# Four more of VectorE's pair sums, read from PSUM, with a ring of their own and a new order of all engines

**Profiler page.** How to read it: one execution, slowest core, us unless ns; L and a number is a source line. 1 busy time by engine, 2 the same in 40 slices (tenths; PEclk the granted TensorE clock), 3 DMA queues, 4 the chain that set the end, 5 groups by cost and what they waited for, 6 DMA issues and landing times.

```text
span 138.5 us, 4151 instructions; the slowest of 8 cores (136.1 to 138.5 us)
## 1 busy us (share of the span) xinstructions
PE 125.4 (91%) x1525; PEld 103.7 (75%) x1525; DVE 105.7 (76%) x455; ACT 94.6 (68%) x186; POOL 90.1 (65%) x103
## 2 busy tenths in 40 slices
PE   7698979999998988999898999989999799989892
PEld 7585959577866776779797896879798678767672
DVE  1239835897899889697899059998899997746792
ACT  0347193547997999999999999999875540070621
POOL 8226551599999499999999999899967000310110
PEclk9999999999999999999999999999999999995999
DMA  4899800000000000000000000000000000000002
GB/s 42 206 265 308 286 34 5 2 7 0 7 0 5 0 0 7 0 0 5 0 0 2 5 0 0 2 0 0 5 0 0 7 0 0 5 0 0 5 0 76
DMA packets 2611, 4.45 MB, mean 32 GB/s; under 512 B 416, under 2 KB 1824, under 8 KB 2464
## 3 DMA queue, kind: packets, MB, share of 16 engines
q1 hardware_dynamic: 2592, 4.20, 11.0%
HBM read 3.94 MB, written 0.26 MB: 30 GB/s over the span
## 4 chain that ended last, share of the span: by engine, by line
PE 48%; POOL 18%; ACT 17%; issue 9%; DVE 6%; ACTq 0%; POOLq 0%; DVEq 0%
POOL b_sum L1134 12%; ACT b_w L856 6%; ACT b_w L863 5%; PE PE L465 5%; PE PA L315 4%; PE PG L465 3%; PE PE L422 2%; PE PF L465 2%; DVE b_w L1417 2%; POOL rstd L1107 2%; PE PA L564 1%; PE PG L481 1%; PE PA L481 1%; PE PA L465 1%; PE PD L444 1%
## 5 line engine op out<-in xcount | busy, mean ns | idle before, releaser
L1134 POOL TENSOR_TENSOR b_sum<-b_sim 128x1024 f32<-128x1024 f32 x28 | 56.9, 2056 | 3.1 <-ACT b_sim L775 3.1
L1107 POOL TENSOR_TENSOR rstd<-variance,neghalf 128x1 f32<-128x1 f32 x16 | 8.7, 549 | 33.3 <-DVE variance L1301 33.2
L856 ACT ACTIVATE b_w<-b_sum,b_below 128x1024 f32<-128x1024 f32 x20 | 22.7, 1153 | 0.5 <-DVE b_below L1395 0.4
L863 ACT ACTIVATE b_w<-b_w,b_thr 128x1024 f32<-128x1024 f32 x20 | 22.7, 1150 | 0.1
L1417 DVE SCALAR_TENSOR_TENSOR b_w<-b_sum,b_thr 128x1024 f32<-128x1024 f32 x12 | 17.2, 1438 | 1.0 <-issue 1.0
L465 PE MATMUL PE<-const,b_w 128*128 128x128 f32 x96 | 14.9, 277 | 1.0 <-ACT b_w L863 1.0
L465 PEld LDWEIGHTS PE<-const,b_w 128*128 128x128 f32 x96 | 10.9, 141 | 2.7 <-ACT b_w L863 1.8
L315 PE MATMUL PA<-ones 128*128 128x128 f32 x56 | 9.0, 319 | 1.0 <-POOL ones L1072 1.0
L465 PE MATMUL PG<-const,b_w 128*128 128x128 f32 x64 | 9.7, 274 | 0.0
L315 PEld LDWEIGHTS PA<-ones 128*128 128x128 f32 x56 | 8.5, 234 | 1.0 <-POOL ones L1072 1.0
L465 PEld LDWEIGHTS PG<-const,b_w 128*128 128x128 f32 x64 | 7.4, 141 | 0.6 <-issue 0.6
(11 more groups left out here) (470 smaller groups left out, 449.9 us busy)
## 6 DMA issues: line engine op xcount, KB each, us to landing
router_then_late<-router_dram SPq DMA_DIRECT2D x1, 1280.0 KB, 9.8
down_t<-down_dram SPq DMA_DIRECT2D x1, 512.0 KB, 8.4
up_sb<-up_dram SPq DMA_DIRECT2D x1, 512.0 KB, 9.2
wt<-w_last_dram SPq DMA_DIRECT2D x1, 320.0 KB, 7.8
const<-table_dram SPq DMA_DIRECT2D x1, 258.0 KB, 5.4
wt<-w_qk_dram SPq DMA_DIRECT2D x1, 256.0 KB, 4.7
out_dram<-router_then_late SPq DMA_DIRECT2D x4, 64.0 KB, 1.6
a_x<-x_dram SPq DMA_DIRECT2D x1, 192.0 KB, 5.3
```

The lines of the kernel that those rows point to most:

```text
L856: act.activation(b_w[:, n % WEIGHTS_HELD, :], b_sum[:, n % SUMS_HELD, :, :].rearrange("p i j -> p (i j)"), ACT.Prelu, bias=b_below[:, t, p ...
L863: act.activation(b_w[:, n % WEIGHTS_HELD, :], b_w[:, n % WEIGHTS_HELD, :], ACT.Relu, bias=b_thr[:, t, place(h):place(h) + 1]).then_inc(S[" ...
L1107: pool.tensor_tensor(rstd[:, i, t:t + 1], variance[:, i, t, 0, 0:1], neghalf[:, :], ALU.pow)\
L1134: pool.tensor_tensor(b_sum[:, n % SUMS_HELD, :, :], b_sim[:, t, 2 * h, :].unsqueeze(2).to_broadcast([P, NKEY, NKEY]), b_sim[:, t, 2 * h + ...
```

**Old kernel.**

- time, 3 runs: 139.17 us (138.73 to 139.79)
- the profiled execution: 140.24 us; span 138.5 us on its slowest core
- PE matmul busy: 125.4 us, 91%
- VectorE (DVE) busy: 105.7 us, 76%
- ScalarE (ACT) busy: 94.6 us, 68%
- GpSimd (POOL) busy: 90.1 us, 65%
- chain that ended last, by engine: PE 48%, POOL 18%, ACT 17%, issue 9%, DVE 6%
- largest line of that chain: POOL b_sum L1134, 12%

**Reference program.**

```python
x = x + xattn_0(layernorm(x), ctx)            # stage a: 16 heads of 8, rotary, softmax
x = x + expert_ffn(layernorm(x))              # stage b, below
x = x + xattn_1(layernorm(x), ctx)            # stage c: heads with key strides 1, 2, 4, 8
x = x + int8_matmul(layernorm(x), rhs)        # stage d: rows rounded by their largest entry

def expert_ffn(x):                            # 8 heads, 32 keys on each of two sides, top 16
    q = (rms(x) * norm_w @ wq).reshape(B, T, 8, 2, 128)
    sim = einsum('bthpd,hkpd->pbthk', q, keys)
    # top 16 of the 32 x 32 sums sim[0][i] + sim[1][j] of each head
    hidden = gelu(x_norm . expert_down[idx]) * relu(final_scores)
    return sum over heads and chosen experts of hidden * expert_up[idx]
```

**Patch.** VectorE makes the sums of heads 3 and 7 of every tile (8 in all) instead of head 7 alone (4). It takes the first of the two operands from the PSUM bank of the similarities, and so waits for the matmul as well as for the copy. Its sums have a ring of four buffers of their own, and GpSimd's ring has nine instead of twelve. The work of every engine stands in a new order, and the PSUM banks are dealt out anew.

```diff
-SUMS_HELD, WEIGHTS_HELD = 12, 6
+SUMS_HELD, VECTOR_SUMS_HELD, WEIGHTS_HELD = 9, 4, 6
-SUMS_BY_VECTOR = ((0, 7), (1, 7), (2, 7), (3, 7))
+SUMS_BY_VECTOR = ((0, 3), (0, 7), (1, 3), (1, 7), (2, 3), (2, 7), (3, 3), (3, 7))

+def sums_of(n):
+    of_vector = (n // EH, n % EH) in SUMS_BY_VECTOR
+    return [m for m in range(4 * EH) if ((m // EH, m % EH) in SUMS_BY_VECTOR) == of_vector], \
+        VECTOR_SUMS_HELD if of_vector else SUMS_HELD
+def slot(n):
+    those, held = sums_of(n)
+    return those.index(n) % held + (SUMS_HELD if held == VECTOR_SUMS_HELD else 0)
+def in_slot_before(n):
+    those, held = sums_of(n)
+    k = those.index(n) - held
+    return those[k] if k >= 0 else None

             def vector_sums(t, h):
                 n = EH * t + h
+                dve.wait_ge(S["b_simmm"], t + 1)
                 dve.wait_ge(S["b_sim_ready"], t + 1)
-                if n >= SUMS_HELD:
-                    sums_read(dve, n - SUMS_HELD)
+                if in_slot_before(n) is not None:
+                    sums_read(dve, in_slot_before(n))
                 dve.tensor_tensor(
-                    b_sum[:, n % SUMS_HELD, :, :],
-                    b_sim[:, t, 2 * h, :].unsqueeze(2).to_broadcast([P, NKEY, NKEY]),
+                    b_sum[:, slot(n), :, :],
+                    at("similar", t)[:, 2 * h * NKEY:(2 * h + 1) * NKEY].unsqueeze(2).to_broadcast([P, NKEY, NKEY]),
                     b_sim[:, t, 2 * h + 1, :].unsqueeze(1).to_broadcast([P, NKEY, NKEY]),
                     ALU.add).then_inc(S["b_sum_by_vector"], 1)
```

Of the new orders, what bears on these sums (TensorE's waits for them; VectorE's order in tile 3; GpSimd's last sums):

```diff
 TensorE
-            similarities(2, ("a_exp", 15))
+            similarities(2, ("b_sum_by_vector", 4))
-            feed_forward(1, ("b_cg_ready", 3))
+            feed_forward(1, ("b_sum_by_vector", 6))
-            scores_c(1, 0)
+            scores_c(1, 0, ("b_sum_by_vector", 8))
 VectorE
             statistics(1, "c")
+            vector_sums(3, 3)
             top_first(3)
-            vector_weights(2, 3)
+            largest_c(0, 0)
             top_rest(3)
+            vector_sums(3, 7)
...
             vector_weights(3, 4)
-            vector_sums(3, 7)
             vector_weights(3, 6)
             vector_weights(3, 7)
 GpSimd
-            pair_sums(3, 1)
             pair_sums(3, 2)
-            pair_sums(3, 3)
             pair_sums(3, 4)
             pair_sums(3, 5)
             root(2, "c")
```

More of the change, by code:

```diff
@@ L77 @@
 HOMES = {
[L78 to L85, removed]
+    "key_weights": "B", "turned_keys": "A", "bias": "F", "rhs": "H", "rows_a": "AADE", "proj_a": "FBBF",
+    "values_a": "FAFB", "scores_a0": "AEDF", "scores_a1": "BHHH", "scores_a2": "EGGG", "scores_a3": "DCEA",
+    "weights_a0": "CDED", "weights_a1": "FBHE", "weights_a2": "GFDH", "weights_a3": "HCBA", "heads_a": "DCBE",
+    "out_a": "BDCE", "rows_b": "EHCC", "similar": "AFFC", "hidden0": "DDHB", "hidden1": "AAGG", "sums0": "GGEA",
+    "sums1": "BBFC", "ffn": "DFEH", "rows_c": "ADFG", "queries_c": "DDGD", "keys_c": "GBFH", "values_c": "CHAD",
+    "scores_c0": "DCGH", "scores_c1": "HDFG", "weights_c0": "CHFD", "weights_c1": "HCBB", "weights_c2": "BFAG",
+    "weights_c3": "AAEH", "maxima_a": "EHGB", "maxima_c": "HCGF", "heads_c": "BDAB", "out_c": "HCFC",
+    "rows_d": "EAAA", "product_d": "HEBH",
 }
@@ L590, in _ @@
             pe.wait_ge(S["ones_ready"], 1)
-            warm(11, "A")
+            warm(4, "A")
+            warm(7, "A")
             rows_a(0)
-            warm(1, "A")
+            warm(1, "B")
             project_a(0)
-            warm(8, "A")
-            values_a(0)
+            warm(7, "A")
+            values_a(0, ("a_rope_ready", 1))
             scores_a(0)
-            values_a(1, ("a_v_ready", 1))
-            values_a(2)
+            products_a(0, ("a_v_ready", 1))
             rows_a(1, ("a_max", 1))
-            warm(3, "E")
+            values_a(1, ("a_xt_ready", 2))
+            turn_maxima_a(0)
             project_a(1)
-            turn_maxima_a(0)
-            products_a(0, ("a_v_ready", 2))
             shifts_a(0)
-            rows_a(2)
-            values_c(0)
+            key_weights(("a_rope_ready", 2))
             weigh_a(0, 0)
@@ L611, in _ @@
             weigh_a(0, 3)
[L612 to L615, removed]
+            scores_a(1)
+            warm(1, "F")
+            output_a(0, ("sim_copied", 1))
             turn_key_weights()
-            project_a(2, ("a_xt_ready", 4))
-            scores_a(1)
+            rows_a(2)
+            values_a(2)
+            project_a(2)
             rows_b(0)
-            warm(2, "B")
+            output_bias(("a_v_ready", 3))
@@ L621, in _ @@
+            keys_c(0, ("a_max", 7))
             similarities(0)
-            project_a(3, ("a_max", 5))
+            rows_a(3)
             turn_maxima_a(1)
-            products_a(1)
+            products_a(1, ("bias_ready", 1))
             shifts_a(1)
[L626 to L629, removed]
+            scores_a(2, ("a_exp", 5))
+            values_a(3, ("a_exp", 6))
+            weigh_a(1, 0, ("a_exp", 8))
@@ L630, in _ @@
+            project_a(3)
+            keys_c(1, ("a_v_ready", 4))
+            turn_maxima_a(2)
             weigh_a(1, 1)
+            keys_c(2, ("a_rope_ready", 4))
+            products_a(2, ("c_kbd_ready", 2))
+            shifts_a(2)
             weigh_a(1, 2)
-            turn_maxima_a(2, ("c_kbd_ready", 1))
             weigh_a(1, 3)
[L634 to L638, removed]
@@ L639, in _ @@
-            weigh_a(2, 0)
+            scores_a(3, ("a_exp", 10))
+            weigh_a(2, 0, ("a_exp", 12))
             weigh_a(2, 1)
-            scores_a(3, ("x1_ready", 2))
+            output_a(1)
             weigh_a(2, 2)
-            warm(1, "G")
-            hidden(0, 1)
[L645 to L652, removed]
@@ new lines, in _ @@
+            warm(3, "C")
+            rows_b(1, ("a_max", 14))
+            output_a(2)
+            turn_maxima_a(3)
+            similarities(1)
+            products_a(3)
+            shifts_a(3)
+            experts(0, 0)
+            experts(0, 1)
+            rows_b(2, ("x1_ready", 3))
+            experts(0, 2)
+            hidden(0, 0, ("a_exp", 13))
+            experts(0, 3)
+            similarities(2, ("b_sum_by_vector", 4))
+            weigh_a(3, 0)
+            weigh_a(3, 1)
+            weigh_a(3, 2)
@@ L668, in _ @@
+            weigh_a(3, 3)
+            hidden(0, 1)
             experts(0, 4)
-            values_c(2, ("b_sim_ready", 3))
+            values_c(0)
+            turn_rhs()
             experts(0, 5)
+            experts(0, 6)
+            hidden(1, 0)
+            experts(0, 7)
+            output_a(3, ("a_ot_ready", 4))
+            feed_forward(0, ("b_gelu", 3))
             hidden(1, 1)
-            experts(0, 6)
-            experts(0, 7)
+            values_c(1)
             experts(1, 0)
@@ L675, in _ @@
             experts(1, 1)
[L676 to L680, removed]
+            rows_b(3)
             experts(1, 2)
             experts(1, 3)
-            rows_b(3, ("c_v_ready", 3))
+            similarities(3)
+            hidden(2, 0)
             experts(1, 4)
             experts(1, 5)
-            similarities(3)
-            hidden(3, 0)
-            experts(1, 6)
@@ L689, in _ @@
-            rows_c(0)
-            experts(1, 7)
-            queries_c(0, ("b_sim_ready", 4))
-            feed_forward(1, ("b_cg_ready", 3))
[L693 to L696, removed]
+            experts(1, 6)
+            rows_c(0, ("b_gelu", 4))
+            experts(1, 7)
+            queries_c(0)
+            feed_forward(1, ("b_sum_by_vector", 6))
+            scores_c(0, 0)
+            scores_c(0, 2)
+            hidden(2, 1)
@@ L697, in _ @@
+            scores_c(0, 1)
+            scores_c(0, 3)
+            values_c(2)
+            experts(2, 0, ("x2_ready", 2))
+            hidden(3, 0)
             experts(2, 1)
-            values_c(3)
-            scores_c(0, 1)
+            rows_c(1, ("c_max", 1))
             experts(2, 2)
+            queries_c(1)
+            hidden(3, 1)
+            scores_c(1, 2)
+            scores_c(1, 0, ("b_sum_by_vector", 8))
+            turn_maxima_c(0)
+            scores_c(1, 3)
+            scores_c(1, 1)
@@ L715, in _ @@
[L715 to L719, removed]
-            weigh_c(0)
-            turn_maxima_c(1)
+            keys_c(3, ("c_exp", 2))
+            turn_maxima_c(1)
+            values_c(3)
+            weigh_c(0)
+            products_c(1, ("c_less_ready1", 1), ("b_cg_ready", 6))
+            shifts_c(1)
+            feed_forward(2)
+            output_c(0, ("c_exp", 5))
@@ L722, in _ @@
+            experts(3, 0, ("c_exp", 8))
             experts(3, 1)
[L723 to L726, removed]
+            weigh_c(1, ("c_v_ready", 4))
             experts(3, 2)
-            queries_c(2, ("c_exp", 8))
             experts(3, 3)
+            rows_c(2)
+            experts(3, 4)
+            queries_c(2, ("b_gelu", 8))
+            experts(3, 5)
+            experts(3, 6)
@@ L730, in _ @@
```

(258 more changed lines are left out.)

74 lines of the change are left out of this document (15 added, 59 removed).

**Outcome.** New time over old: 0.9655, so faster.

| | before | changed |
|---|---|---|
| time | 139.09 us (138.73 to 139.79, 4 runs) | 134.71 us (134.10 to 135.13, 4 runs) |
| ratio to before | 1 | 0.9655, 95% interval 0.9610 to 0.9699 |
| spans of the 8 cores in the profile | 136.1 to 138.5 us | 132.1 to 133.4 us |
| DVE / ACT / POOL / PE busy | 105.7 / 94.6 / 90.1 / 125.4 us | 107.7 / 93.6 / 80.2 / 119.1 us |

The change makes the kernel 3.4% faster, 4.4 us. Part of the fall in PE busy is 11 fewer `warm` matmuls (22 of the trace's matmul records).

A forecast was written before the change was run, and what follows sets the result against it. GpSimd, ScalarE and TensorE were taken as close to full from 80 to 100 us, then VectorE to 110. Last-tile savings of 2.1 to 3.0 less 1 gave 139.17 - 1.6 = 137.6; another 0.3 off gave 137.3 us, range 135.0 to 139.9.

The forecast's parts named there:

- VectorE's sums would take 1.25 us whatever GpSimd does: VectorE's sums in all tiles: with one operand from PSUM, about 1.25 us each, against 1904 ns on average before.
- two SBUF operands meeting GpSimd's traffic: Reason given for VectorE's slow sums: 2.72 us while GpSimd was summing, 1.22 us after GpSimd had finished.
- What stands ahead of the last tile's threshold would cost 0.7 us net: Ahead of the thresholds: 1 us lost to extra sums and TensorE's bank waits, 0.3 us gained in tiles 0 to 2.
- 1 us against the gain: Part of the 2.4 us of extra sums ahead of thresholds, plus TensorE's waits before bank reuse: 1 us together.
- 0.3 us for tiles 0 to 2: GpSimd's earlier sums, 12% of the chain, give ScalarE some freedom in those tiles: another 0.3 us off.
- Behind that threshold 2.1 to 3.0 us would be won: Last tile: head 7's sum moved ahead, 1.22 us, plus 0.9 us for each of one or two weights: 2.1 to 3.0 us.
- VectorE's last sum (1.22 us) moves ahead of the threshold: Last tile: VectorE's sum of head 7 leaves the stretch between the weights, 1.22 us.
- the weights no longer run beside GpSimd's sums: Last tile: weights fall from 2.19 to about 1.3 us, 0.9 us for each of one or two.
- The extra sums would cost VectorE 2.4 us: VectorE over four tiles: eight sums take 10.0 us in place of 7.6, a cost of 2.4 us.
- GpSimd's last sum would be done 6 to 8 us earlier: GpSimd loses four sums, 8.2 us of work; its last sum, done at 106.8 us, comes some 6 to 8 us earlier.

**Why the prediction had the direction right and the size wrong.**

The forecast was 137.3 us, 1.9 us faster; the kernel took 134.71, 4.4 us faster and below the range of 135.0 to 139.9.

**The main cause.** When VectorE adds two operands from SBUF while GpSimd does the same, they take turns; with the first operand from PSUM they don't. With that operand alone put back to SBUF the kernel took 141.74 us instead of 134.71, a loss of 7.0 us, more than the whole gain. The order and banks alone, with VectorE's four sums from SBUF, took 138.30 and 140.04 us, as before. With the PSUM operand and only those four sums on VectorE, the kernel took 136.13 us (136.09 to 137.65), so moving four more is worth some 1 to 2 us of the gain.

The last tile shows where each part acts. Its threshold is taken here as done when VectorE writes `b_below` for it; its last expert product is the last matmul with `up_sb`. The table has medians over the eight cores of each kernel's profiled execution, in us; from the last product to the end all of them take 18.8 or 18.9 us.

| kernel | last tile's threshold at | from it to the last expert product | span |
|---|---|---|---|
| before: four sums on VectorE, from SBUF | 97.3 | 20.6 | 136.8 |
| old order, eight sums, all from SBUF | 101.8 | 21.2 | 141.8 |
| old order, eight sums, four of them from PSUM | 110.5 | 21.2 | 150.6 |
| new order, four sums from SBUF | 99.9 | 18.0 | 136.8 |
| new order, four sums from PSUM | 96.7 | 17.8 | 133.5 |
| new order, eight sums from SBUF | 102.4 | 17.5 | 138.8 |
| new order, eight sums, tile 0's two from SBUF | 99.3 | 17.8 | 136.1 |
| changed: new order, eight sums from PSUM | 95.6 | 17.8 | 132.4 |

With four sums from SBUF, the new order shortens the stretch behind the last threshold by 2.6 us and makes the one ahead of it 2.6 us longer, so its time is that of before. The operand and the moved sums act ahead of the threshold: they bring it from 99.9 to 95.6 us.

**VectorE's sums would take 1.25 us whatever GpSimd does: right.** They took 1205 to 1224 ns. The reason given, two SBUF operands meeting GpSimd's traffic, held as well: from SBUF they took 1220 to 2929 ns in the same order.
The Trainium skill, "SBUF — State Buffer", section "Who interferes with whom", says that a VectorE instruction with two SBUF inputs contends with a GpSimd instruction that reads SBUF, that the shared port pair is an exclusive lock and the order of issue decides who blocks, and that an instruction with at most one SBUF input, outside the two-port modes, does not contend. The traces agree: a pair of 1.2 us sums took 4.96 us beside GpSimd's 1.9 us ones, in turns, and 2.34 us from PSUM.

**What stands ahead of the last tile's threshold would cost 0.7 us net: this is the step that failed.** The forecast set 1 us against the gain, for the extra sums ahead of the thresholds and for TensorE's waits before banks are used again, and gave back only 0.3 us for tiles 0 to 2, since the path to the end was taken to be the last tile alone. Measured, the last tile's threshold came 1.7 us earlier (97.3 to 95.6 us), a difference of 2.4 us from the forecast, which is nearly all of the 2.5 us that it was off. In the changed kernel no engine waits for VectorE's sums, and within the new order the operand and the moved sums are worth 4.3 us ahead of that threshold. Much of this lies early: with the SBUF operand in tile 0 alone, at 29 us, the threshold of the last tile came 3.7 us later and the kernel took 139.27 us, a loss of 4.6 us. There the pair of sums lasts 2.6 us longer, the attention maxima behind it come 2.4 us later, TensorE waits 3.1 us for them, and the granted clock falls to 0.71 to 0.92 on the cores from 30 to 40 us.

**Behind that threshold 2.1 to 3.0 us would be won: right in size, in part by luck.** On core 0 the stretch from the last threshold to the last product fell from 20.6 to 17.8 us, 2.8 us. The forecast gave as reasons that VectorE's last sum (1.22 us) moves ahead of the threshold and that the weights no longer run beside GpSimd's sums. Both came true: the last tile's six weights of VectorE took 7.7 us together instead of 9.7. But the new order with only four sums, all from SBUF, has a stretch of 18.0 us too, though its weights took 8.8 us, and the old order with that sum moved ahead has one of 21.2 us, and still of 20.1 and 20.3 us on the two cores whose weights took 7.7 and 7.8 us. So the 2.8 us come with the new order; which of its moves makes them is not shown.

**The extra sums would cost VectorE 2.4 us: right in size.** Its sums take 9.7 us instead of 7.6.

**GpSimd's last sum would be done 6 to 8 us earlier: wrong.** It ended at 106.3 us, against 106.8. In the new order it stands behind a small power that waits for VectorE's variance, and GpSimd idles 6.8 us before that. GpSimd's relief lies earlier: 16.0 us of 20 busy from 80 to 100 us, where it was 19.5.

**How much of the 7.0 us is the clock.** With all eight sums from SBUF one core kept its full clock and spanned 137.1 us, the others, at a mean of 0.975 to 0.988, 137.9 to 140.2; the changed kernel's cores span 132.1 to 133.4. So as far as one core can tell, some 4 to 5 us of the loss are turns and the waits behind them, and up to 3 us on a core come on top where the clock fell. With the SBUF operand in tile 0 alone, the one core that kept its full clock in some execution spanned 134.6 us, 1.2 to 3.2 us above the cores of the changed kernel (131.4 to 133.4 us).

**What stays open.** The new order alone gains nothing in the time, but each PSUM read holds a bank of the similarities, and the old order with four such reads took 156.30 us, TensorE waiting up to 5.4 us for them. The operand's worth in an old order with banks dealt for it was not tried, nor which of the other moves in the new order matter.

**What to carry to other kernels.**

Where VectorE and GpSimd both run long two-operand work, count VectorE's instructions with two SBUF operands: each costs its own time and the other engine's. If one operand still lies in PSUM, read it there, and pay with a bank held until the read, which the order must allow for. Price a saving at the earliest place where it delays what TensorE waits for, not only at the last tile. Where a change also reorders the work, compare points that both orders must pass, as the last threshold here, and not the first product that happens to come earlier.

**What the runs showed of the hardware.**

VectorE's pair sum takes the same time from PSUM and SBUF as from SBUF twice when GpSimd is idle (1205 to 1224 ns against 1210 to 1220 at the least); only the turns differ. A single-source form does not escape by reading one tensor twice: VectorE's weights, which name `b_sum` as both tensor operands, took 1274 ns at the least and 3054 at the most in the changed kernel, still beside GpSimd's sums:

```profile
L1431 DVE SCALAR_TENSOR_TENSOR b_w<-b_sum,b_thr x12: 1274/1282/3054, 46.7 to 109.1; 128x1024 f32<-128x1024 f32 x12
```

And 2.4 us on VectorE at 30 us became 4.6 us at the end. Part of that lies in the granted clock, which was 0.71 to 0.92 on the cores from 30 to 40 us, where TensorE waited 3.1 us on core 0. In another execution the one core that kept its full clock spanned 134.6 us, the others 135.2 to 136.9 us.
